# Weight loads and zero fill on ScalarE's queue, norm rows loaded contiguously, and new engine orders in a gated attention and expert kernel

## The edit

The loads of W1, of its bias and of W2 move from SyncE's queue to ScalarE's queue. The zero fill of x_rows is made by three transfers of 6144 rows in place of 18 of 1024 rows, and these stand later in ScalarE's order: after score 1.5, after score 2.5 and among the stacks of batch 5. The layer-norm weight and bias come in as eight contiguous rows and are turned on TensorE beside the matmul of gamma, in place of two loads that put each of 512 values on its own. The first fill of brow moves from GpSimd to VectorE. Scatter and gather become steps of half a batch. The orders of all five engines are new; the lines below show the start of four of them and where the zero fill stands.

```diff
--- before.py
+++ after.py
@@ -36,6 +36,7 @@
 NL = 3
 GROUPS_OF = ((0, 1, 2), (3, 4, 5), (6,), (7,))
 TAKEN = 6
+CLEAR = 6144
 FEW = 16 * 15
...
 ORDER = dict(
     SP="""
-        loads; load 1; ctx_load 0; ctx_load 1; w1_bias; w2_load; turn_max 0.0; load 2; load 3; ctx_load 2; turn_max 0.1; turn_max 1.0;
...
+        loads; load 1; ctx_load 0; ctx_load 1; turn_max 0.0; turn_max 0.1; load 2; load 3; ctx_load 2; turn_max 1.0; ctx_load 3;
...
     POOL="""
-        spread; fold_gates; turn 0; w1_sub 0; w1_sub 1; w1_sub 2; w1_sub 3; w1_sub 4; w1_sub 5; w1_sub 6; w1_sub 7; norm 1; turn 1;
...
+        spread; turn 0; turn 1; fold_gates; norm 1; w1_sub 0; w1_sub 1; w1_sub 2; w1_sub 3; w1_sub 4; w1_sub 5; w1_sub 6; w1_sub 7;
...
     ACT="""
-        spread; turn 0; fold_gates; stacks 0.0; clear 0; clear 1; clear 2; clear 3; clear 4; clear 5; clear 6; stacks 0.1; clear 7;
-        clear 8; clear 9; clear 10; clear 11; stacks 0.2; stacks 0.3; values_in 0; clear 12; clear 13; clear 14; ctx_turn 0; clear 15;
-        clear 16; clear 17; w1 0; turn 1; w1 1; score 0.0; w1 2; w1 3; score 0.1; score 0.2; stacks 1.0; w1 4; stacks 1.1; stacks 1.2;
-        w1 5; score 0.3; values_in 1; w2 0; score 0.4; w2 1; w2 2; w2 3; stacks 1.3; turn 2; score 0.5; w2 4; w2 5; score 0.6; w1 6;
...
+        spread; w1_load; turn 0; fold_gates; stacks 0.0; stacks 0.1; stacks 0.2; stacks 0.3; values_in 0; ctx_turn 0; turn 1;
+        score 0.0; score 0.1; score 0.2; stacks 1.0; stacks 1.1; stacks 1.2; values_in 1; w1_bias; w2_load; score 0.3; score 0.4; w1 0;
+        w1 1; w1 2; w1 3; w1 4; score 0.5; stacks 1.3; turn 2; score 0.6; score 0.7; value 0.5; score 0.8; w1 5; w1 6; score 0.9; w1 7;
...
+        score 1.5; clear 0; score 1.6; score 1.7; score 1.8; w2 4; ctx_turn 2; value 1.5; ctx_kv 2; score 1.9; turn_y 0; score 1.10;
...
+        value 1.13; w2 6; gate 0; stacks 3.3; turn 4; score 2.2; score 2.3; ctx_turn 3; score 2.4; score 2.5; w2 7; clear 1; score 2.6;
...
+        score 3.9; score 3.10; score 3.11; score 3.12; score 3.13; stacks 5.0; stacks 5.1; clear 2; turn_y 2; score 4.0; score 4.1;
...
@@ -318,9 +320,9 @@
         thr = sb("thr", [P, 2, 2])
         wfcT = sb("wfcT", [P, F], F16)
         wprT = sb("wprT", [P, FC, P])
-        lnw = sb("lnw", [P, FC])
+        ln_rows = sb("ln_rows", [2 * FC, P])
+        ln_cols = sb("ln_cols", [P, 2 * FC])
         lnwg = sb("lnwg", [P, FC])
-        lnb = sb("lnb", [P, FC])
         cb = sb("cb", [P, P])
 
         xin = sb("xin", [P, TT, C])
@@ -507,7 +509,7 @@
             for n, w in ((0, L0_xattn_Wq), (2, L0_xattn_Wcq)):
                 sp.dma_start(raw[:, n, :], w).then_inc(sems["w_in"], 16)
                 sp.dma_start(bc[:, n, :], w[P - 1:P, :].broadcast_to([P, P])).then_inc(sems["w_in"], 16)
-            sp.wait_ge(sems["pool_set"], set_by["brow_zero"])
+            sp.wait_ge(sems["expand"], 1)
             for n, b in enumerate([L0_xattn_bq, L0_xattn_bk, L0_xattn_bcq, L0_xattn_bv]):
                 sp.dma_start(brow[P - 1:P, n, :], row(b)).then_inc(sems["b_in"], 16)
             sp.wait_ge(sems["pool_set"], set_by["cin_ready"])
@@ -530,20 +532,6 @@
                 for n, (w, b) in ((2, (L1_xattn_Wk, L1_xattn_bk)), (3, (L1_xattn_Wv, L1_xattn_bv))):
                     sp.dma_start(cxw[0:CC, n, :], w).then_inc(sems["few_in"], 16)
                     sp.dma_start(cxw[CC:CC + 1, n, :], row(b)).then_inc(sems["few_in"], 16)
-                sp.dma_start(staging[:].rearrange("p (e f) -> p e f", e=E), L0_ffn_W1.rearrange("e d f -> d e f"))\
-                    .then_inc(sems["w1_in"], 16)
-                sp.dma_start(rest[:].rearrange("p (e f) -> p e f", e=E),
-                             L0_ffn_W1[:, P - 1, :].rearrange("(a e) f -> a e f", a=1).broadcast_to([P, E, F])).then_inc(sems["w1_in"], 16)
-
-            def w1_bias(_):
-                sp.wait_ge(sems["w1_sub"], E)
-                sp.dma_start(rest[P - 1:P, :], L0_ffn_b1.rearrange("(a e) f -> a (e f)", a=1)).then_inc(sems["b1_in"], 16)
-
-            def w2_load(_):
-
-                sp.wait_ge(sems["w1_sub"], E)
-                sp.dma_start(staging[:].rearrange("p (e c d) -> p e c d", e=E, c=FC),
-                             L0_ffn_W2.rearrange("e (c h) d -> h e c d", h=P)).then_inc(sems["w2_in"], 16)
 
             def ctx_load(b):
                 sp.wait_ge(sems["pool_set"], set_by["consts"])
@@ -584,15 +572,14 @@
                 sp.wait_ge(sems["max_ps"], count("max_ps", B - 1))
                 sp.dma_start(wfc_raw.rearrange("p (c d) -> p c d", d=P), L1_ffn_W_fc.rearrange("(c h) d -> h c d", h=P)).then_inc(sems["wf_in"], 16)
                 sp.dma_start(wpr_raw, L1_ffn_W_proj).then_inc(sems["wf_in"], 16)
-                with nc.allow_non_contiguous_dma(reason="512 values"):
-                    sp.dma_start(lnw[:], L1_ffn_ln_w.rearrange("(c h) -> h c", h=P)).then_inc(sems["lnw_in"], 16)
-                    sp.dma_start(lnb[:], L1_ffn_ln_b.rearrange("(c h) -> h c", h=P)).then_inc(sems["lnw_in"], 16)
+                sp.dma_start(ln_rows[0:FC, :], L1_ffn_ln_w.rearrange("(c h) -> c h", h=P)).then_inc(sems["lnw_in"], 16)
+                sp.dma_start(ln_rows[FC:2 * FC, :], L1_ffn_ln_b.rearrange("(c h) -> c h", h=P)).then_inc(sems["lnw_in"], 16)
 
             def ffn_out(b):
                 sp.wait_ge(sems["xo"], count("xo", b))
                 sp.dma_start(out[b].rearrange("(t p) c -> p t c", p=P), xo[:, b % NL]).then_inc(sems[f"out{b % NL}"], 16)
 
-            run("SP", dict(load=load, ctx_load=ctx_load, turn_max=turn_max, ffn_out=ffn_out, loads=loads, w1_bias=w1_bias, w2_load=w2_load,
+            run("SP", dict(load=load, ctx_load=ctx_load, turn_max=turn_max, ffn_out=ffn_out, loads=loads,
                      fetch=fetch, store=store, tern_load=tern_load))
             for n in range(NL):
                 sp.wait_ge(sems[f"out{n}"], 16 * len(range(n, B, NL)))
@@ -607,9 +594,8 @@
                 ins.then_inc(sems["pool_chain"], 1)
                 pool.wait_ge(sems["pool_chain"], linked[0])
 
-            g.memset(brow[:], 0.0).then_inc(sems["pool_set"], 1)
+            g.memset(cxw[:], 0.0).then_inc(sems["pool_set"], 1)
             g.memset(cin[:], 0.0)
-            g.memset(cxw[:], 0.0).then_inc(sems["pool_set"], 1)
             g.memset(minus_half[:], -0.5)
             g.memset(xn_a[:, :, C - 1:C], 1.0)
             link(g.memset(eps[:], LN_EPS))
@@ -641,7 +627,7 @@
                 g.tensor_scalar(brow[:, 0:4, :], brow[:, 0:4, :], SCALE, None, ALU.mult).then_inc(sems["brow64"], 1)
                 pool.wait_ge(sems["ctxw_in"], 64)
                 g.tensor_scalar(cx64[:], cxw[:, 0:2, :], SCALE, None, ALU.mult).then_inc(sems["cx64"], 1)
-                pool.wait_ge(sems["expand"], 2)
+                pool.wait_ge(sems["expand"], 3)
                 for op_k, p in ((1, P - 1), (3, CC)):
                     o = wstack_hi[:, op_k, :, :, ONES]
                     g.affine_select(out=o, in_=o, compare_op=ALU.not_equal, fill=SCALE, base=-p,
@@ -714,15 +700,13 @@
                 g.tensor_tensor(pair_rows[:, b % 3, :, C:2 * C], xn_b[:, b % 2], pair_rows[:, b % 3, :, 0:C], ALU.subtract)\
                     .then_inc(sems["rows"], 1)
 
-            def scatter(n):
-                pool.wait_ge(sems["zeros"], 16 * (ROWS // 1024))
-                pool.wait_ge(sems["pos"], n + 1)
-                for b in GROUPS_OF[n]:
-                    pool.wait_ge(sems["rows"], count("rows", b))
-                    for t in range(TT):
-                        for k in range(2):
-                            g.indirect_dma_start(out=x_rows[:], out_offset=bass.IndirectOffsetOnAxis(ap=pos[:, TT * b + t, k:k + 1], axis=0),
-                                                 in_=pair_rows[:, b % 3, t, :], in_offset=None).then_inc(sems[f"scat{b % 3}"], 16)
+            def scatter(b, t):
+                pool.wait_ge(sems["zeros"], 16 * (ROWS // CLEAR))
+                pool.wait_ge(sems["pos"], group_of(b) + 1)
+                pool.wait_ge(sems["rows"], count("rows", b))
+                for k in range(2):
+                    g.indirect_dma_start(out=x_rows[:], out_offset=bass.IndirectOffsetOnAxis(ap=pos[:, TT * b + t, k:k + 1], axis=0),
+                                         in_=pair_rows[:, b % 3, t, :], in_offset=None).then_inc(sems[f"scat{b % 3}"], 16)
 
             def w1_sub(e):
                 pool.wait_ge(sems["w1_in"], 32)
@@ -741,17 +725,16 @@
                 pool.wait_ge(sems["w2_scaled"], e + 1)
                 g.tensor_tensor(w_all[:, e, 3, :], staging[:, part], w_all[:, e, 2, :], ALU.subtract).then_inc(sems["w2_lo"], 1)
 
-            def gather(b):
+            def gather(b, t):
                 pool.wait_ge(sems["routed"], 3)
                 for n in range(2):
                     pool.wait_ge(sems[f"store{n}"], 16 * len(range(n, TILES, 2)))
                 if b >= 2:
                     pool.wait_ge(sems["acc"], count("acc", b - 2))
-                for t in range(TT):
```

(64 more changed lines are left out.)

265 lines of the change are left out of this document (127 added, 138 removed).

## The computation

```python
x = x + tanh(g_xattn[0]) * L0_xattn(layernorm(x), ctx, ...)   # 16 heads, causal self + cross, softmax
x = x + tanh(g_ffn[0]) * L0_ffn(layernorm(x), Wg, bg, W1, b1, W2, b2)
...
def L0_ffn(x, Wg, bg, W1, b1, W2, b2):
    gate_scores = softmax(x @ Wg + bg)
    topk_scores, topk_idx = top_k(gate_scores, 2)
    ...
    for e in range(8):
        h = gelu(x @ W1[e] + b1[e])          # W1: (8, 128, 512)
        output += (h @ W2[e] + b2[e]) * combine_w[..., e:e + 1]   # W2: (8, 512, 128)
...
x = x + tanh(g_xattn[1]) * L1_xattn(layernorm(x), ctx, ctx, ...)
def L1_ffn(x, W_fc, ln_w, ln_b, W_proj):
    h = gelu(x @ absmean(W_fc).T)
    h = (h - mean) * rsqrt(var + eps) * ln_w + ln_b
    return h @ absmean(W_proj).T
x = x + tanh(g_ffn[1]) * L1_ffn(layernorm(x), W_fc, ln_w, ln_b, W_proj)
```

## The kernel as it stood

| | before |
|---|---|
| median of 3 runs | 546.5 us |
| profiled execution | 546.93 us, span 545.2 us |
| granted TensorE clock, mean | 0.865 |
| busy: PE / DVE / ACT / POOL | 408.7 / 375.3 / 299.2 / 201.1 us |
| DMA moved | 31.45 MB |

### Profiler output for the unedited kernel

How to read it: one execution, slowest core, us unless ns; L and a number is a source line. 1 busy time by engine, 2 the same in 40 slices (tenths; PEclk the granted TensorE clock), 3 DMA queues, 4 the chain that set the end, 5 groups by cost and what they waited for, 6 DMA issues and landing times.

```text
span 545.2 us, 11345 instructions
## 1 busy us (share of the span) xinstructions
PE 408.7 (75%) x4270; PEld 263.6 (48%) x4270; DVE 375.3 (69%) x755; ACT 299.2 (55%) x432; POOL 201.1 (37%) x363
## 2 busy tenths in 40 slices
PE   0642778999999998589998844469999505477976
PEld 0421433645565454244554423348998504255856
DVE  4476396787888799479788447737676325488874
ACT  2222697777686865176766621038888504155742
POOL 7671435122333043724232273600000078666241
PEclk9965697989999998699999866559999957689999
DMA  3999100000000000100000020113343111010011
GB/s 92 368 409 384 28 22 1 8 2 23 7 22 1 3 16 7 48 23 1 2 2 4 7 83 16 39 39 76 82 103 95 58 48 44 24 35 25 1 31 29
DMA packets 40188, 31.45 MB, mean 58 GB/s; under 512 B 21044, under 2 KB 33605, under 8 KB 40133
## 3 DMA queue, kind: packets, MB, share of 16 engines
q1 hardware_dynamic: 34754, 16.76, 11.1%
q10 hardware_dynamic: 3332, 9.77, 4.5%
q0 software_dynamic: 2048, 4.20, 2.5%
HBM read 11.97 MB, written 15.60 MB: 51 GB/s over the span
## 4 chain that ended last, share of the span: by engine, by line
PE 49%; DVE 16%; issue 8%; DMA 7%; ACT 6%; POOL 5%; another core or an unknown queue 4%; SPq 3%; DVEq 0%; ACTq 0%; POOLq 0%
PE ps L915 8%; PE ps L822 7%; DVE smax L1421 5%; PE ps L1009 4%; PE ps L897 4%; PE ps L1020 4%; DMA cinb<-in_ctx_dram 3%; PE ps L798 3%; PE ps L1108 2%; SPq L558 2%; DMA stack_f<-shift 2%; PE ps L876 2%; POOL wstack_hi L752 2%; DVE stack_f L1404 2%
## 5 line engine op out<-in xcount | busy, mean ns | idle before, releaser
L1421 DVE TENSOR_REDUCE smax<-ps 128x4 f32<-128x1024 f32 (+1 forms) x112 | 132.7, 1218 | 28.8 <-PE ps L876 22.2
L1199 ACT ACTIVATE probs<-ps 128x1024 f32<-128x1024 f32 x112 | 112.3, 1025 | 49.7 <-PE ps L897 30.7
L706 POOL TENSOR_SCALAR_AFFINE_SELECT probs<-probs 128x512 f32<-128x512 f32 (+1 forms) x48 | 37.8, 792 | 107.6 <-ACT probs L1199 107.5
L915 PE MATMUL ps<-probs,vpad_all 128*32 128x256 f32 (+1 forms) x1024 | 71.7, 386 | 1.2 <-ACT probs L1199 0.6
L752 POOL DMA_INDIRECT wstack_hi<-y_rows,y_pos x32 | 30.7, 959 | 90.0 <-DMA y_rows<-y_sb 81.1
L897 PE MATMUL ps<-stack_f 32*128 32x256 f16 (+1 forms) x512 | 43.5, 274 | 21.6 <-DMA stack_f<-shift 11.6
L1404 DVE SCALAR_TENSOR_TENSOR stack_f<-ps,hi 128x1024 f16<-128x1024 f32 x32 | 38.6, 1220 | 21.1 <-ACT hi L1179 20.7
L822 PE MATMUL ps<-xh_a,wstack_hi 128*128 128x256 f16 x128 | 38.1, 298 | 8.5 <-DVE xl_a L1397 5.6
L897 PEld LDWEIGHTS ps<-stack_f 32*128 32x128 f16 x512 | 14.7, 95 | 51.2 <-issue 18.4
L724 POOL DMA_INDIRECT x_rows<-pair_rows,pos x32 | 31.7, 990 | 17.4 <-issue 17.4
L822 PE MATMUL ps<-xl_a,wstack_hi 128*128 128x256 f16 x128 | 38.0, 297 | 0.0
(11 more groups left out here) (272 smaller groups left out, 836.4 us busy)
## 6 DMA issues: line engine op xcount, KB each, us to landing
x_rows<-wbuf ACTq DMA_DIRECT2D x18, 512.0 KB, 11.9
y_rows<-y_sb SPq DMA_DIRECT2D x23, 128.0 KB, 2.0
staging<-in_L_ffn_W_dram SPq DMA_DIRECT2D x1, 2048.0 KB, 8.6
rest<-in_L_ffn_W_dram SPq DMA_DIRECT2D x1, 2048.0 KB, 18.6
xin<-in_x_dram SPq DMA_DIRECT2D x8, 128.0 KB, 2.4
stack_f<-shift SPq DMA_DIRECT2D x64, 2.0 KB
out_dram<-w_mem SPq DMA_DIRECT2D x8, 128.0 KB, 1.8
cin<-in_ctx_dram SPq DMA_DIRECT2D x8, 64.0 KB, 2.2
```

Of the source, the lines that this page charges most:

```text
L706: g.affine_select(out=p, in_=p, compare_op=ALU.is_ge, fill=0.0, base=0, pattern=[[0, 4 if u < 4 else 8], [1, P]], channel_multiplier=-1).t ...
L915: ins = mm(PO[32 * j:32 * j + 32, col:col + nq], vpad[b % 2][:, kind, kb, hd, :], probs[(14 * b + u) % 3][:, at:at + nq], start=(u in (0, ...
L1199: sc.activation(probs[n % 3][:], big("score", b, u), ACT.Exp, scale=D ** -0.5).then_inc(sems["probs"], 1)
L1421: v.tensor_reduce(o, i, AX.X, ALU.max).then_inc(sems["max_out"], 1)
```

## Measured

New time over old: 0.964, so faster.

The kernel after takes 526.44 us (median of 10 runs, 524.52 to 530.04) against 546.55 us (542.49 to 549.67) for the kernel before in the same runs. The ratio is 0.964, with a 95% interval of 0.9605 to 0.9674. That is 20.1 us less; 14 us less had been forecast.

The account below looks back on a forecast made before the run. DMA traffic, with a chain of waits for the context load and shift rows, was taken to bound the start. Sum: 546.5 - 13 (start) + 1 (late fills) - 2 (change to experts) = 532.5 us, range 525 to 542 us.

Parts of the forecast that it names:

- What bounds the start: From 27 to 57 us: DMA traffic, busy share 1.00 at 376 GB/s, with waits for a context load and shift rows.
- The first score was expected near 40 us: First exponential scores, at about 57 us before, should start near 40 us, 17 us earlier.
- the load of batch 1 behind W1: At the start, W1 still loads ahead and holds the second batch's loads and the context load some 10 us.
- the fill: Zero fill at the start, 18 transfers of 512 KB within about 9 MB or 25 us of traffic, taken out of this stretch.
- The landing of 4.03 us: In the chain of waits at the start, the landing of the last of the first shift rows, 4.03 us.
- the total for the start: At the start, 17 us earlier scores less 4 us taken back, so 13 us stay.
- 4 us back from the 17 us: Maxima and stacks done in the stall now compete with scores while ACT and PE are busy from 57 to 90 us.
- 1 us for the three late fills: Fills of 3.1 MB, about 8 us each, may delay shift rows in batches 2 to 5; 1 us for all.
- earlier scatters and contiguous norm rows: Around the change to the experts, these may give 2 us.

## Looking back

### Why the prediction was right, and where it missed

Main cause of the measured 20.1 us: the first exponential score no longer waits behind the weight loads in SyncE's queue, and the new orders of steps waste less time at the change to the experts. With the W1, bias and W2 loads alone put back on SyncE's queue ahead of the first shift rows (the turned maxima that the first scores need), in the new orders, the kernel took 536.83 us instead of 526.94 us: 9.9 us, the largest part that one edit could show. A further 7.1 us lie between the last exponential score and the first expert matmul and go with the new orders, which is argued below by exclusion, as the orders were not changed alone. The remaining 3 us or so were not separated.

**What bounds the start.** The prediction took the DMA traffic from 27 to 57 us and SyncE's queue as what holds the first scores. That was right. The first score was expected near 40 us and started at 40.0 us instead of 57.5 us, and the load of batch 1 behind W1 cost 6.42 us in the chain where about 10 us had been expected. The traces show both limits: of the 17.5 us, 7.5 us lie ahead of the first finished maxima (44.1 us before, 36.6 us after), which had waited for a context load in the traffic (with the fill alone moved late they were ready at 36.0 us), and 10.0 us lie between these and the first score (13.4 against 3.4 us), in the issue and landing of the shift rows. The landing of 4.03 us, which the prediction took for that of the last of them, is that of the second, which with the first is all that the first score waits for.

**Which part of the traffic.** The prediction named the fill first and gave it no price apart from the weight loads. Taken alone, the fill's move in the old orders gave about 5.9 us (540.84 against 547.37 us), and its return to the start in the new orders cost nothing measurable (525.15 us), though it delayed the first score by 8.0 us. SyncE's queue was the harder limit: with the weight loads back in it, in the new orders, SyncE waited for GpSimd's eight subtractions until 5.9 us after the maxima were ready, and the first shift row then took 5.21 us to issue behind W2. In the kernel before that wait was hidden, as the maxima themselves came later, and the transfers in the queue did the harm (8.57 us for one issue). So the forecast of the first score held through both limits together, while its step from an earlier first score to an earlier end did not hold for the fill; that the total for the start came out close owes something to luck. The parts do not add. With the fill late and the shift rows ahead of W2, but the old orders, the kernel took 543.26 us against 547.95 us (ratio 0.9963), and ScalarE in its old order waited 10.25 us for the bias load ahead of the first score.

**How much of it stays.** The prediction took 4 us back from the 17 us because later engines are nearly full, and 1 us for the three late fills. Measured in the profiles: 17.5 us earlier at the first score, 13.3 us at the last, so 4.2 us were given back in all, where 5 us had been taken. What of it the late fills cost was not separated; each landed in 11.3 us where about 8 us had been expected.

**The change to the experts: the term that was mis-sized.** The prediction gave "earlier scatters and contiguous norm rows" 2 us. The stretch from the last exponential score to the first expert matmul gave 7.1 us (48.0 to 40.9 us), and neither of the two made it. With the norm rows again loaded as single values the kernel after took 522.29 us and the stretch 40.8 us; with the contiguous rows alone the kernel before took 549.79 us (ratio 0.9995) and the stretch 49.4 us. With the scatters of three batches run together again the kernel took 527.79 us and the stretch 43.7 us, but the last score came 1.8 us earlier. Of ten kernels traced, in all four that had the old orders the stretch was 48.0 to 49.7 us, and in all six with the new orders 40.6 to 43.7 us, whatever else differed. So it goes with the new orders and the half-batch steps of scatter and gather that come with them; a kernel with these orders put in alone was not run. Three pieces of it show in the traces, two gains and one loss.

First, in the old orders VectorE converts the tile numbers while GpSimd works, and takes 1765 ns for 23 elements a partition; in the new ones it takes 168 ns. The timeline of VectorE and GpSimd before:

```profile
352.28 1.12 POOL L724 DMA_INDIRECT x_rows<-pair_rows,pos  x1 [0.30 <-issue]
...
352.87 1.76 DVE L1547 TENSOR_SCALAR tile_w<-tile_e 128x23 int32<-128x23 f32 x1
353.42 1.17 POOL L742 TENSOR_TENSOR w_mem<-staging,w_mem 128x512 f16<-128x512 f32 x1
...
354.76 0.18 DVE L1552 SCALAR_TENSOR_TENSOR tile_row<-tile_e,tile_u 128x23 int32<-128x23 f32 x1
...
357.21 0.42 DVE L1524 TENSOR_TENSOR x<-ps,x 128x256 f32<-128x256 f32 x1
```

and after:

```profile
333.55 0.17 DVE L1549 TENSOR_SCALAR tile_w<-tile_e 128x23 int32<-128x23 f32 x1
...
333.89 0.24 DVE L1554 SCALAR_TENSOR_TENSOR tile_row<-tile_e,tile_u 128x23 int32<-128x23 f32 x1
...
334.05 0.41 DVE L1526 TENSOR_TENSOR x<-ps,x 128x256 f32<-128x256 f32 x1
```

The last W2 split (L742) stands ahead of the last row preparations in GpSimd's new order, and runs at 298.74 us, long before the routing.

Second, the bias of batch 4 is added 0.15 us behind the routing in the new order (334.05 against 333.89 us) and 2.45 us behind it in the old one (357.21 against 354.76 us), where the copies of the first expert weights stood between, and the first expert matmul stands behind these bias steps on TensorE.

Third, and against these 3.9 us, the new order of TensorE puts the bias step of batch 7 ahead of the first expert matmul as well, where the old one has it behind. Each bias step takes a round of 2.8 us through TensorE, ScalarE and VectorE (357.21 to 360.04 us before, 334.05 to 336.87 us after), and three rounds stand there in place of two. So from the start of the conversion of the tile numbers to the first expert matmul only 1.1 us are gained (9.93 against 8.85 us).

The other 6.0 us lie ahead of that conversion (38.1 against 32.1 us from the last score). Most of them go with waits on VectorE and ScalarE for which the profile names no releaser. Behind the last score VectorE has 7.3 to 11.5 us of them in the four kernels with the old orders and 2.0 to 2.9 us in the six with the new ones, and ScalarE has them there only in the old orders. The semaphore events in the traces show what they wait for: TensorE. In the kernel before, for one, the bias matmuls that VectorE's wait of 4.7 us is for end at 317.19 us by their record, and their semaphore rises at 319.75 us. All 80 such waits over 0.6 us in the ten traces ended on a semaphore that only TensorE raises, and 78 of them began within a run of GpSimd's indirect transfers; these runs fill about 79 us of each kernel. They also stand inside the attention stage, in all ten kernels. Why TensorE's semaphores rise late there is open: neither the single-value loads nor a run of 12 scatters behind the last score brings the waits about alone.

**The sum.** 14 us were forecast and 20.1 us measured; 526.44 us lies near the fast end of the range from 525 to 542 us. Nearly all of the difference is the stretch to the experts, 7.1 instead of 2 us, with 1.3 us more at the last score.

### What to carry to other kernels

A transfer that must wait for another engine's work should not stand in a queue ahead of small transfers that the next stage needs. Look in the chain of waits for a queue whose small transfer costs microseconds to issue: the price is the wait, where it ends later than the small transfer is ready, and the backlog of the transfer ahead. Putting the large loads back ahead of the small ones cost 9.9 us here. An earlier first step is not yet a gain: with first scores 9.1, 14.2 and 17.5 us earlier, three kernels here ended about 5.9, 2 and 20.1 us earlier, as the orders behind could use it or not, so compare how much work is done by a later time.

### What the runs showed of the hardware

A VectorE tensor_scalar over 128 x 23 elements took 1765 to 1771 ns in all four kernels with the old orders, and 167 to 168 ns in all six with the new ones. In the trace of the kernel before it ran from 352.87 to 354.63 us, and GpSimd's transfer issue and tensor_tensor ran from 352.28 to 354.59 us, so it ended as GpSimd did. The Trainium skill, "SBUF — State Buffer", section "Who interferes with whom", says that tensor_scalar can enter a mode that shares a port pair with GpSimd and that whoever comes second is blocked for the whole instruction of the other. The trace agrees as far as the two ends go; an experiment that moves only GpSimd's instruction was not run.

Behind the W2 transfer of 2 MB in the same queue, the first shift row of 2 KB took 5.21 us to issue and the next 3.94 us to land, and 8.57 us and 4.03 us with the fill running beside it. In a free queue a row took 0.57 to 0.72 us to issue and 1.62 us to land.
